# Field transposes as two half-height matmuls that share the units' PSUM turns; the last MLP taken layer by layer; last row sums on VectorE

## What was changed

Transposes: each 128 x 128 tile is transposed by two matmuls, on its upper and its lower 64 rows, into the two banks of a turn of `uacc`; in passes 1 and 2 two stages share a turn, in pass 0 one. One copy by ScalarE puts both banks in order. Tail: zt, h1, h2 and y of the last MLP go layer by layer over both column blocks; the early part of h1 is added by VectorE instead of by a matmul with the identity, and ScalarE's Relu then runs in SBUF. The last five rows units are summed by VectorE and stand in the first 0.6 of their stage. The ids are loaded in two parts, weights of pass 0 wait for gathers, and the constants of the event simulation differ.

```diff
-PAIRED = 1
+TOGETHER = (1, 2, 2)
-FEW = 2
-RUN = 10
+FEW = 1
+RUN = 9
+LOADS_AHEAD = 3
+LAST_BY_VECTOR = 5
+LAST_ROWS_BY = 0.6
-GATHER_SLACK = 12000
-PACE = 1.4
-QUOTA = ({"scalar": 0.86, "gpsimd": 0.06, "vector": 0.08},
+GATHER_SLACK = 9000
+PACE = 1.2
+QUOTA = ({"scalar": 0.82, "gpsimd": 0.04, "vector": 0.14},
          {"scalar": 0.72, "gpsimd": 0.28, "vector": 0.00},
-         {"scalar": 0.68, "gpsimd": 0.32, "vector": 0.00})
-BACKLOG = {"scalar": 22937, "gpsimd": 14152, "vector": 12078}
-HALVE_TWICE = 1.0
+         {"scalar": 0.58, "gpsimd": 0.42, "vector": 0.00})
+BACKLOG = {"scalar": 35838, "gpsimd": 16981, "vector": 9662}
+HALVE_TWICE = 0.2
...
-            step = 2 if p >= PAIRED and 2 * self.tiles_of(p) * P <= BANK else 1
+            step = TOGETHER[p]
...
-                for c in range(0, width, w):
-                    self.tasks += [Task("zt", p, layout.row_tiles - 1, c, c + w)]
-                    self.tasks += [Task("h1", p, n, c, c + w, late, True) for n in range(N1)]
-                    self.tasks += [Task("h2", p, n, c, c + w) for n in range(N2)]
-                    self.tasks += [Task("y", p, 0, c, c + w)]
+                parts = range(0, width, w)
+                self.tasks += [Task("zt", p, layout.row_tiles - 1, c, c + w) for c in parts]
+                self.tasks += [Task("h1", p, n, c, c + w, late, True) for c in parts for n in range(N1)]
+                self.tasks += [Task("h2", p, n, c, c + w) for c in parts for n in range(N2)]
+                self.tasks += [Task("y", p, 0, c, c + w) for c in parts]
...
+            if u in self.last_rows:
+                best = "vector"
...
-                if kind == "unit" or (kind == "mlp" and n >= self.late_tasks):
+                if kind in ("unit", "transpose") or (kind == "mlp" and n >= self.late_tasks):
                     self.turns.append((kind, n))
-                elif kind in ("transpose", "mlp"):
+                elif kind == "mlp":
                     self.side.append((kind, n))
...
-            sp.dma_start(idx[:, :, :], ids.rearrange("(t p) f -> p t f", p=P)).then_inc(idx_loaded, 16)
+            sp.dma_start(idx[:, 0:early, :], by_tile[:, 0:early, :]).then_inc(idx_loaded, 16)
...
+                    if plan.load_paced(n) is not None:
+                        sp.wait_ge(gathered[0][plan.load_paced(n)], 32 * plan.tiles_of(0))
...
-                    act.activation(xt[:, at:at + (k1 - k0) * wide], acc("transpose", n)[:, 0, 0:(k1 - k0) * wide],
+                    cols = (k1 - k0) * wide
+                    act.activation(xt[:, at:at + cols].rearrange("p (t h b) -> p h t b", h=2, b=D),
+                                   acc("transpose", n)[:, :, 0:cols // 2].rearrange("p h (t b) -> p h t b", b=D),
                                    ACT.Copy).then_inc(x_copied, 1)
...
+                elif kind == "mlp_out" and tasks[n].added:
+                    task = tasks[n]
+                    act.wait_ge(h1_added, add_count[n])
+                    h1 = h1t[:, task.n, task.c0:task.c1]
+                    act.activation(h1, h1, ACT.Relu, bias=b1_sb[:, task.n:task.n + 1]).then_inc(
+                        mlp_out_by["scalar"], 1)
...
+                    dve.tensor_tensor(h1, acc("mlp", n)[:, 0, 0:task.c1 - task.c0], h1, ALU.add).then_inc(h1_added, 1)
...
-                            at = ((k - k0) * tiles + t) * P
-                            last = pe.matmul(acc(kind, n)[:, 0, at:at + P],
-                                             gathered_into(p, k, PASSES[p][0] + t), ident[:, :],
-                                             start=(at == 0), stop=(at == (k1 - k0) * tiles * P - P), is_transpose=True)
+                            at = ((k - k0) * tiles + t) * D
+                            x = gathered_into(p, k, PASSES[p][0] + t)
+                            for h, part in enumerate((slice(0, D), slice(D, 2 * D))):
+                                last = pe.matmul(acc(kind, n)[:, h, at:at + D], x[part, :], ident[part, part],
+                                                 start=True, stop=True, is_transpose=True)
...
-                        if task.added:
-                            wait_operand(task.p, "h1_part", task.c0, n)
-                            pe.matmul(dst, ident[:, :], h1t[:, task.n, cols], start=True, stop=False)
```

More of the change, by code:

```diff
@@ L159, in __init__ @@
         self.stage_of = [s for s, span in enumerate(self.of_stage) for _ in span]
+        rows = [u for u, unit in enumerate(self.units) if unit.kind == "rows"]
+        self.last_rows = rows[len(rows) - LAST_BY_VECTOR:]
         self.loaded = [s for s, (_, k) in enumerate(self.stages) if width_of(k, D)]
@@ L225, in stack, with load_paced @@
         return before + k % X_STACKS * wide, wide
+    def load_paced(self, n):
+        p, k = self.stages[self.loaded[n]]
+        return k - LOADS_AHEAD if p == 0 and k > LOADS_AHEAD else None
     def half_of(self, p):
@@ L250, in stage_units @@
                                blocks=[layout.block_of[k, k, g] for g in range(2)]))
-        at = [((j + 0.5) / len(rows), 0, unit) for j, unit in enumerate(rows)]
+        by = LAST_ROWS_BY if (p, k) == self.stages[-1] else 1.0
+        at = [((j + 0.5) / len(rows) * by, 0, unit) for j, unit in enumerate(rows)]
         at += [((j + 0.5) / len(others), 1, unit) for j, unit in enumerate(others)]
@@ L279, in freed_by @@
         kind, n = turn
-        return {"unit": ("product", n), "transpose": ("x_copy", n), "mlp": ("mlp_out", n)}[kind]
+        if kind == "mlp":
+            return "add" if self.tasks[n].added else "mlp_out", n
+        return {"unit": ("product", n), "transpose": ("x_copy", n)}[kind]
     def field_ends(self, p):
@@ L362, in sync @@
             if n < len(self.loaded) and (self.load_after[n] is None or units_done(self.loaded[self.load_after[n]])) and (
-                    n < W_LOADS or units_done(self.loaded[n - W_LOADS])):
+                    n < W_LOADS or units_done(self.loaded[n - W_LOADS])) and (
+                    self.load_paced(n) is None or have(("gather", 0, 2 * self.load_paced(n) + 1))):
                 return ("load", n), *dma(475, max(400, 2.2 * width_of(stages[self.loaded[n]][1], self.D)))
@@ L407, in scalar @@
             for t in outs:
-                if have(("mlp", t)):
+                if have(("add" if tasks[t].added else "mlp", t)):
                     return ("mlp_out", t), 0.9 * (tasks[t].c1 - tasks[t].c0) + 160, None
@@ L422, in vector @@
         def vector():
+            for t in outs:
+                if tasks[t].added and have(("mlp", t)) and ("add", t) not in done:
+                    return ("add", t), (tasks[t].c1 - tasks[t].c0) / 0.96 + 150, None
             u = todo["product"]
@@ L432, in vector @@
             for t in outs:
-                if have(("mlp", t)) and busy["scalar"] > now + 600:
+                if have(("mlp", t)) and not tasks[t].added and busy["scalar"] > now + 600:
                     return ("mlp_out", t), (tasks[t].c1 - tasks[t].c0) / 0.96 + 150, None
@@ L446, in tensor @@
                 early = self.group_of.index(s) - stage_now()
-                can_transpose = have(("gather", p, 2 * k1 - 1)) and side_free() and early <= X_AHEAD and (
+                can_transpose = have(("gather", p, 2 * k1 - 1)) and turn_free() and early <= X_AHEAD and (
                     self.region_ends(s) is None or have(("product", self.region_ends(s))))
             def transpose():
-                return run("full", ("transpose", s), 107 * (k1 - k0) * self.tiles_of(p), 200)
-            if can_transpose and (early <= 1 or mode[0] == "full"):
+                return run("rows", ("transpose", s), 112 * (k1 - k0) * self.tiles_of(p), 200)
+            if can_transpose and (early <= 1 or mode[0] == "rows"):
                 return transpose()
@@ L512, in mlp @@
                     before.append(("next" if task.p else "w1", 0))
-                n = {"zt": 0.85, "h2": 6.8, "y": 3.4}.get(task.kind) or 1.69 * (len(task.tiles) + task.added)
+                n = {"zt": 0.85, "h2": 6.8, "y": 3.4}.get(task.kind) or 1.69 * len(task.tiles)
                 n *= task.c1 - task.c0
@@ L552, in rehearse @@
                 if e == "tensor":
-                    mode[0] = {"unit": "rows", "sum": "cols"}.get(kind, "full")
+                    mode[0] = {"unit": "rows", "transpose": "rows", "sum": "cols"}.get(kind, "full")
                 if kind in todo:
                     todo[kind] += 1
-                if kind == "unit" or (kind == "mlp" and n >= self.late_tasks):
+                if kind in ("unit", "transpose") or (kind == "mlp" and n >= self.late_tasks):
                     self.turns.append((kind, n))
-                elif kind in ("transpose", "mlp"):
+                elif kind == "mlp":
                     self.side.append((kind, n))
@@ L668, in build @@
         mlp_acc = sem("mlp_acc")
+        h1_added = sem("h1_added")
         mlp_out_by = {"scalar": sem("mlp_out_by_scalar"), "vector": sem("mlp_out_by_vector")}
```

(20 more changed lines are left out.)

## The computation

```python
e = jnp.stack([tbl_f[ids[:, f]] for f in range(40)], axis=1)      # 1024 x 40 x 64
vi, vj = e[:, i_idx, :], e[:, j_idx, :]                           # i < j, 780 pairs
viW = jnp.einsum('bpd,pde->bpe', vi, W)
z = jnp.einsum('bpe,bpe->bp', viW, vj)
h = jnp.concatenate([z, dense_ctx], axis=1)                       # 1024 x 796
h = jnp.maximum(h @ W_top1 + b_top1, 0.0)
h = jnp.maximum(h @ W_top2 + b_top2, 0.0)
y = h @ W_top3
```

## Where the time went without the edit

| what | value |
| --- | --- |
| time, median of 3 | 629.03 us |
| the profiled execution's own time | 629.39 us |
| its span in the profile | 627.4 us |
| busy: TensorE, ScalarE, VectorE, GpSimd | 598.1, 571.2, 487.8, 413.6 us |
| share of the chain of waits: TensorE, ScalarE, all else | 92%, 3%, 5% |
| granted clock of TensorE | 0.997 |
| TensorE busy in 0 to 30 us, and in 600 to 627.4 us | 12.53 us, 22.34 us |
| first gather's wait for the ids' load | 2.94 us |

### One profiled run, no edit

How to read it: one execution, slowest core, us unless ns; L and a number is a source line. 1 busy time by engine, 2 the same in 40 slices (tenths; PEclk the granted TensorE clock), 3 DMA queues, 4 the chain that set the end, 5 groups by cost and what they waited for, 6 DMA issues and landing times.

```text
span 627.4 us, 13969 instructions
## 1 busy us (share of the span) xinstructions
PE 598.1 (95%) x3780; PEld 292.8 (47%) x3780; DVE 487.8 (78%) x481; ACT 571.2 (91%) x4515; POOL 413.6 (66%) x434
## 2 busy tenths in 40 slices
PE   0889999999999999999999999999999999999987
PEld 0435555555556555555355344443443333333344
DVE  0348998999799999998773889888999999997100
ACT  1069999999999999999999999999999999999972
POOL 5777777777788778887787889888888712120000
PEclk9989999999999999999999999999999999999999
DMA  6122444447533444332422112125221222000000
GB/s 201 27 70 70 125 145 127 135 112 261 184 103 81 135 145 150 110 114 53 158 58 69 21 21 76 55 73 194 84 87 25 85 77 73 13 2 1 1 1 0
DMA packets 22702, 55.23 MB, mean 88 GB/s; under 512 B 7745, under 2 KB 9153, under 8 KB 20706
## 3 DMA queue, kind: packets, MB, share of 16 engines
q1 hardware_dynamic: 12386, 43.86, 20.8%
q0 software_dynamic: 10240, 10.51, 8.4%
HBM read 54.33 MB, written 0.00 MB: 87 GB/s over the span
## 4 chain that ended last, share of the span: by engine, by line
PE 92%; ACT 3%; POOL 1%; DMA 1%; issue 1%; DVE 1%; DVEq 0%
PE uacc L979 28%; PE uacc L989 27%; PE zacc L1002 18%; PE side L1030 6%; PE side L961 4%; PE uacc L983 3%; ACT prod L831 3%; PE uacc L1030 2%; PE side L1035 1%; PE uacc L1035 1%; POOL emb L800 1%; DMA emb<-in_tbl,idx 1%; DVE prod L894 1%; PE uacc L1023 1%; DMA idx<-in_ids 0%
## 5 line engine op out<-in xcount | busy, mean ns | idle before, releaser
L831 ACT ACTIVATE prod<-prod 128x64 f32<-128x64 f32 x2208 | 528.0, 251 | 2.6 <-DVE prod L894 2.6
L831 ACT ACTIVATION_READ_ACCUMULATOR prod<-prod 128x1 f32 x2208 | 436.4, 198 | 0.0
L894 DVE TENSOR_TENSOR prod<-uacc,xt 128x1024 f32<-128x1024 f32 (+1 forms) x224 | 247.9, 1121 | 52.7 <-PE uacc L989 47.5
L894 DVE TENSOR_TENSOR prod<-uacc,emb 128x1024 f32<-128x1024 f32 x196 | 236.3, 1216 | 31.5 <-PE uacc L979 30.5
L800 POOL DMA_INDIRECT staged<-in_tbl,idx x192 | 181.7, 946 | 53.1 <-issue 48.8
L979 PE MATMUL uacc<-w_sb,xt 64*128 64x512 f32 x784 | 204.3, 608 | 3.2 <-ACT xt L822 3.0
L989 PE MATMUL uacc<-xt,w_sb 64*128 64x256 f32 (+1 forms) x1144 | 196.8, 457 | 2.1 <-ACT xt L822 2.1
L800 POOL DMA_INDIRECT emb<-in_tbl,idx x128 | 121.1, 946 | 40.6 <-issue 36.0
L811 POOL TENSOR_TENSOR prod<-prod 128x512 f32<-128x512 f32 x110 | 110.7, 1008 | 56.2 <-DVE prod L894 51.0
L989 PEld LDWEIGHTS uacc<-xt,w_sb 64*128 64x128 f32 x1144 | 106.0, 189 | 81.9 <-issue 50.4
L1002 PE MATMUL zacc<-prod,pick 128*32 128x256 f32 (+1 forms) x1264 | 117.1, 452 | 1.3 <-DVE prod L894 1.3
(11 more groups left out here) (34 smaller groups left out, 106.1 us busy)
## 6 DMA issues: line engine op xcount, KB each, us to landing
w_sb<-in_weights SPq DMA_DIRECT2D x6, 1152.0 KB, 5.2
w_sb<-in_weights SPq DMA_DIRECT2D x6, 1024.0 KB, 4.9
w_sb<-in_weights SPq DMA_DIRECT2D x6, 896.0 KB, 6.8
w_sb<-in_weights SPq DMA_DIRECT2D x6, 768.0 KB, 4.5
w_sb<-in_weights SPq DMA_DIRECT2D x6, 640.0 KB, 5.2
w_sb<-in_weights SPq DMA_DIRECT2D x3, 1280.0 KB, 5.9
w_sb<-in_w SPq DMA_DIRECT2D x2, 1792.0 KB, 10.2
w_sb<-in_weights SPq DMA_DIRECT2D x6, 512.0 KB, 7.9
```

The source lines that it names most:

```text
L831: last = act.activation(pv[:, j * D:(j + 1) * D], pv[:, j * D:(j + 1) * D], ACT.Copy, accum_out=zv[:, j:j + 1])
L894: dve.tensor_tensor(v, u_in, e, ALU.mult).then_inc(prod_ready, 1)
```

## Measured

Change in run time: +0.93%.

The kernel after the change takes 634.94 us (634.68 to 635.17, 4 runs) against 629.03 us before: a ratio of 1.0093, with a 95% interval of 1.0076 to 1.0111. The change makes the kernel slower by 5.9 us, where 610 was forecast.

What follows compares the result with a forecast made beforehand. The prediction took TensorE, with 92% of the chain of waits, to bound the kernel where the change acts. Its terms summed as 629.0 - 11.5 - 3.4 - 2.4 - 0.5 - 1 = 610.2 us; it predicted 610, range 602 to 619.

Steps and rivals of the forecast that it cites:

- Transposes: 11.5 us less on TensorE: Transposes between units: half height saves 0.25 us for each of 50 groups, 12.5 us, minus 1 for added instructions.
- the strongest way to the other side: Transposes hold one of three turns until ScalarE has copied: 24 + 8.5 us added, time about 643; slower given 0.06.
- The price of switching: Around a lone stage of full-height transposes on TensorE: 0.16 + 0.10 + 0.09 = 0.35 us paid for switching.
- The tail: 3.4 + 2.4 + 0.5 us: MLP tail: eight identity matmuls leave, 3.4 us; layers cover four waits, 2.4; five last row sums on VectorE, 0.5.
- The first load: 1 us: At the start: the smaller first load of ids gives about 1 us of the 2.94 that the first gather waits.
- The new shares: nothing: Row sums: work moves off ScalarE, which holds 3% of the chain and is not on the path; given nothing.

## Review

### Why the prediction was wrong

The cause of the measured outcome, stated outright: the new tail does gain, but the new shares of the row sums and the lower threshold for column sums cost more than that, and the new transposes gain next to nothing, since they hold turns that the units need. Taking the change part by part, each step measured: the kernel before takes 629.0 us; with the MLP's tail by layers, the last sums by VectorE, the loads in parts and the gathers' constants it takes 621.1; with the new shares of the row sums on top, 629.9; with the threshold for column sums lowered from two waiting units to one, 636.0; and with the half-height transposes in the units' turns, which is the whole change, 634.9. So the first step gives 7.9 us, the shares take 8.8, the lower threshold takes 6.1, and the transposes give 1.1. The prediction had 7.3 for the parts of the first step (3.4 + 2.4 + 0.5 + 1), nothing for the shares, nothing for the threshold and 11.5 for the transposes; these four differences make up the 25 us between 610 and 634.9.

The split holds for this order of steps. The threshold put alone into the kernel before cost 11.0 us, and the kernel with all but the transposes changed (636.0) is 3.9 us faster than that one (639.9). If the first step is worth 7.9 us there too, the shares cost 4.0 us beside the low threshold, not 8.8 (an estimate from these runs). What is fixed is the sum: shares and threshold together cost 14.9 us (621.1 to 636.0).

In what follows a step of TensorE is the time from the start of a group of matmuls to the start of the next, less the idle time between them.

**Transposes: 11.5 us less on TensorE.** This step failed. The time came off TensorE: the steps of the transposes fell from 26.3 to 14.8 us. What failed is the step from TensorE's time to the end, which gained 1.1 us. The transposes now stand in one of the three turns that the units' products use, and TensorE then runs out of free turns. With full-height transposes, moving them from a bank of their own into the turns, and nothing else, cost 10.9 us (629.9 to 640.8). Half height, with two stages to a turn in the last pass, gave 9.8 us back (640.8 to 631.0). Together that is 1.1 us slower with the threshold at two and 1.1 us faster with it at one, both within the spread of the kernels compared (628.6 to 631.6 and 634.2 to 636.7). With the threshold at one, the 11.4 us that the transposes save in steps come back as 5.3 us of idle time and 5.4 us of column sums. The prediction named this as the strongest way to the other side, at 24 us for 40 turns; the measured price, with the threshold at two, is 10.9 us for 50 turns, or 0.22 us each, smaller than the rival had it and still all of the gain. It should have stood in the sum as a term, not behind it as a risk.

**The price of switching.** The prediction took 0.35 us of switching for a lone group of transposes, 0.16 in the transposes and 0.19 in the units beside them, and from that about 0.25 for each of 50 groups. The mechanism is seen: in the kernel before, a unit ahead of transposes takes 0.96 us where one inside a run takes 0.86, and in the kernel after, units ahead of transposes inside a run take 0.86 at five places. That the size came out as 11.5 is luck. The 11.5 us measured are in the transposes' own steps alone, because half-height transposes are also cheaper than the prediction had them: eight tiles in 0.49 us, where four took 0.59. The prediction had allowed nothing for that. The units' steps, in which part of the gain was to lie, rose by 2.2 us, while 49 more runs of column sums stood between them.

**The tail: 3.4 + 2.4 + 0.5 us.** This held, and was a little low: the MLP's steps fell by 4.5 us and the idle time before them in the tail from 3.5 to 0.7, and the stretch from the tail's first transposes of z to the end of the span shrank by 7.2 us. The 0.5 us for the last row sums on VectorE was not measured by itself.

**The first load: 1 us.** It held: the first gather starts at 3.05 us instead of 3.96, and the units of the fourth stage at 25.45 instead of 27.13. How much of that reaches the end was not measured by itself.

**The new shares: nothing.** This step failed. The prediction reasoned that ScalarE is not on the path, so taking work from it is free. In the kernel without the new transposes and threshold the new shares cost 8.8 us; alone in the kernel before, 9.5 us (638.5 against 629.0). Most of the 8.8 us stands in the units' steps (7.6 us longer). Some 5 us of it, by estimate, is one stretch late in the last pass, in which TensorE runs 16 units without a column sum between them: VectorE is busy for all of 520 to 540 us, the units start 1.13 us apart instead of 0.86, and then TensorE waits 1.07 us for ScalarE's copy of the sums. That stretch is only in kernels that have both the new shares and the threshold of two. The work taken from ScalarE went to VectorE and GpSimd, but VectorE's busy time rose by only 3.1 us in all (495.3 to 498.4), so its load alone does not account for the loss. Where a share of 3% on the chain speaks of ScalarE, it says nothing of the engine that gets the work.

**The threshold for column sums: not mentioned.** This is the term that the prediction missed. The threshold is the number of sums that must wait before TensorE takes them up while no unit can start; it went from two to one, and the length of list that forces TensorE to take them from ten to nine. It costs 4.0 us in the kernel after (634.9 against 631.0 with both put back), 6.1 us with the transposes in their own bank, and 11.0 us alone in the kernel before (639.9 against 629.0). The column sums go to four groups of 32 columns that run side by side. One unit 512 wide has two blocks: alone it takes 0.98 us, and two units together take 1.00. With the threshold at one TensorE took up 24 such sums alone, where it had been 2, and the column sums rose from 111.5 to 129.4 us. The 22 more are about 11 us of that, by estimate (0.98 alone, 0.50 as half of a pair). The event simulation that fixes the order prices a sum by its columns alone (1024 x 1.675 / 4 + 15 = 444 ns for such a unit, and 120 ns for a change to sums), so to it a lone sum looks little more than half as dear as it is. That this mispricing set the loss was not tried with the price put right. The Trainium skill, in "TensorEngine Tiling (Array Packing)", under Key Properties, says that tiles can load and multiply in parallel; this trace agrees, as two units cost what one does.

**How the parts meet.** The costs don't add. The new transposes alone in the kernel before cost 13.9 us, but only 1.1 beside the new shares, tail and loads with the threshold at two. And where the turns are held, the low threshold puts sums into time that would else be waits: putting it back freed 16.5 us of column sums, of which 13.5 came back as idle time (+7.1) and longer steps of units (+6.4). So the largest difference between the two profiles, 17.9 us in one row, is worth only 4.0 us when it is undone.

**What stays open.** Which of the three constants behind the shares costs the 8.8 us, and in which pass, wasn't tried; nor were the shares put back in the whole change, or the new transposes run with the old shares and the new tail. That VectorE's added sums delay the products is argued from the units' longer steps and its full load in one stretch, not shown by a run of its own. Nor is it shown why TensorE took up no sums in that stretch: one lone sum before a full bank, held back by the threshold of two, would fit. Half-height transposes outside the units' turns weren't tried, as the two halves fill two banks and only one was free.

### What to carry to other kernels

When work moves onto a buffer ring that another stage turns over, price the turns it holds as well as the engine time it saves; one run with the old work in the new place gives that price. When matmuls run side by side in column groups, count their cost by how many groups a run fills, in the profile and in any model that orders the work. And try a shift of work between engines by itself, even when the relieved engine is off the path: here it cost 8.8 and 9.5 us.

### What the runs showed of the hardware

- Column sums on two of the four groups of 32 columns cost as much as on all four: 0.98 us for the two 512-wide blocks of one unit (4 records), 1.00 for the four of two units (8 records). Three units (12 records) take 1.84 and four (16 records) 1.97.
- Half-height transposes of float32 on two row groups side by side are cheap: on the mean of their turns 0.28 us for two tiles, 0.34 for four and 0.54 for eight, or 0.05 us for each of the last four. Full-height ones take 0.44 for two on the mean (0.37 for most) and 0.59 for four. In the chain of waits, where a piece starts when the one ahead has ended, a unit behind column sums takes 1.06 us and one inside a run 0.86; from start to start the same 0.20 us shows as 0.10 in the unit behind a switch and 0.10 in the one ahead of it (0.96 each). The Trainium skill says in "TensorEngine Tiling (Array Packing)", Key Properties, that changing the tiling mode drains TensorE; by that rule the unit behind a run of column sums is the longer one, and the trace agrees (1.06 against 0.86).
- The granted clock early in the span differed between kernels without setting the order of their times. From 24 to 28 us it was 0.50 in the kernel after (the 1.2 GHz level) and 1.00 in the kernel before (2.4 GHz). In the kernel after it began to fall between 22 and 24 us; from 20 to 22 us TensorE had been busy for 1.13 us there and for 1.53 in the kernel before. The units of the fourth stage took 2.93 us for 12 records in both, at 25.45 us at the low level and at 27.13 us at the high one, and the kernel after was still 1.7 us ahead behind them.
